# Indirect transfers of a routed mixture, issued by GpSimd in groups of eight with a wait for each group's landing

## What was changed

After every eighth indirect transfer of a scatter, and after every eighth of a gather (four tiles, two choices each), GpSimd waits until the transfers so far have landed, on the semaphore that they count up anyway. 112 scatters and 112 gathers per mixture make 14 + 14 such waits, 56 in all. Nothing else changes.

```diff
 DCH = 2
+BURST = 8
...
     def scatter(self, pool, part):
         for k in range(2):
             pool.wait_ge(self.slotted, 2 * part + k + 1)
             for t in range(self.tiles[part]):
                 pool.indirect_dma_start(self.XD[part], bass.IndirectOffsetOnAxis(self.slot[:, part, k, t:t + 1], 0),
                                         self.XN[part][:, t], None
                                         ).then_inc(self.scattered[part], 16)
+                if t % BURST == BURST - 1:
+                    pool.wait_ge(self.scattered[part], 16 * (k * self.tiles[part] + t + 1))
...
     def gather(self, pool, part):
...
         for t in range(self.tiles[part]):
             for k in range(2):
                 pool.indirect_dma_start(self.GY[part][:, k, t], None, self.YD[part][0:self.units[part] * UNIT * BS],
                                         bass.IndirectOffsetOnAxis(self.slot[:, part, k, t:t + 1], 0)
                                         ).then_inc(self.gathered[part * 4 + t // (TH // 4)], 16)
+            if t % (BURST // 2) == BURST // 2 - 1:
+                pool.wait_ge(self.gathered[part * 4 + t // (TH // 4)], 16 * 2 * (t % (TH // 4) + 1))
```

## What the kernel has to compute

```python
def _L2_ffn_ref(x, gate_w, gate_b, w1, w2, w3):     # L3_ffn is the same function
    logits = jnp.einsum('bsd,de->bse', x, gate_w) + gate_b
    probs = jax.nn.softmax(logits, axis=-1)
    top_probs, top_idx = jax.lax.top_k(probs, 2)
    top_probs = top_probs / jnp.sum(top_probs, axis=-1, keepdims=True)
    dispatch = jnp.sum(jax.nn.one_hot(top_idx, n_experts, dtype=x.dtype) * top_probs[..., None], axis=-2)
    h1 = jnp.einsum('bsd,edh->bseh', x, w1)
    h2 = jnp.einsum('bsd,edh->bseh', x, w2)
    hidden = jax.nn.silu(h1) * h2
    expert_out = jnp.einsum('bseh,eho->bseo', hidden, w3)
    return jnp.einsum('bseo,bse->bso', expert_out, dispatch)

# reference: the layers in order
x = _L0_conv_ref(x, ...)                      # position term
x = x + _L1_conv_ref(_gn(x), ...)             # linear attention and depthwise convolution
t = _to_tokens(x)
t = t + _L2_attn_ref(_ln_t(t), ...)           # causal pooling
t = t + _L2_ffn_ref(_ln_t(t), ...)            # mixture 1
t = t + _L3_attn_ref(_ln_t(t), ...)           # linear layer
t = t + _L3_ffn_ref(_ln_t(t), ...)            # mixture 2
x = _from_tokens(t, x)
```

## The kernel as it stood

| what | value |
|---|---|
| time, median of 3 runs | 987.47 us (987.31 to 989.38) |
| profiled execution: its own time | 995.25 us |
| profiled execution: its span | 993.2 us |
| PE (TensorE) busy | 672.5 us, 68% |
| DVE (VectorE) busy | 567.9 us, 57% |
| POOL (GpSimd) busy | 514.3 us, 52% |
| ACT (ScalarE) busy | 288.1 us, 29% |
| DMA queue of GpSimd's transfers (software_dynamic) | 14336 packets, 14.71 MB, 6.3% of the 16 engines |
| chain that ended last | POOL gy L1089 5%, issue 2%, the rest below 1% each |

### One profiled run, no edit

How to read it: one execution, slowest core, us unless ns; L and a number is a source line. 1 busy time by engine, 2 the same in 40 slices (tenths; PEclk the granted TensorE clock), 3 DMA queues, 4 the chain that set the end, 5 groups by cost and what they waited for, 6 DMA issues and landing times. The chain is left out here.

```text
span 993.2 us, 13626 instructions
## 1 busy us (share of the span) xinstructions
PE 672.5 (68%) x4275; PEld 480.2 (48%) x4275; DVE 567.9 (57%) x1050; ACT 288.1 (29%) x556; POOL 514.3 (52%) x494
## 2 busy tenths in 40 slices
PE   3887957213459899799718963299438997950894
PEld 2786954213412388687613443234326776840222
DVE  6477673688776433353576658755483543530685
ACT  1354325111313333353320121201214533520232
POOL 1063240431777776077257741777117724774774
PEclk9998987555569875797957985589756976985897
DMA  4000921000701033344371100000003433530813
GB/s 123 6 1 3 286 85 22 0 1 3 197 24 46 30 97 85 85 105 103 86 120 30 26 17 1 26 26 27 7 3 94 129 82 86 128 86 17 191 26 101
DMA packets 83784, 64.89 MB, mean 65 GB/s; under 512 B 24342, under 2 KB 71270, under 8 KB 83716
## 3 DMA queue, kind: packets, MB, share of 16 engines
q1 hardware_dynamic: 67944, 48.90, 19.7%
q0 software_dynamic: 14336, 14.71, 6.3%
q10 hardware_dynamic: 1435, 0.40, 0.2%
HBM read 36.57 MB, written 27.39 MB: 64 GB/s over the span
## 5 line engine op out<-in xcount | busy, mean ns | idle before, releaser
L1089 POOL DMA_INDIRECT gy<-blocks_y,L_ffnslot x224 | 220.3, 984 | 152.8 <-issue 67.4
L1077 POOL DMA_INDIRECT blocks_x<-L_ffnlxm,L_ffnslot x112 | 111.7, 997 | 104.7 <-DVE L_ffnslot L1433 71.2
L1077 POOL DMA_INDIRECT blocks_x<-L_ffnmxm,L_ffnslot x112 | 115.7, 1033 | 72.1 <-DVE L_ffnslot L1433 38.2
L1460 DVE TENSOR_TENSOR L_ffnhid<-L_ffngate,L_ffnps 128x512 f32<-128x512 f32 x88 | 60.5, 688 | 140.6 <-ACT L_ffngate L1345 140.6
L1287 PE MATMUL L_ffnps<-L_ffnxc,L_ffnwr 64*128 64x128 f32 x1408 | 125.8, 329 | 0.1
L1287 PEld LDWEIGHTS L_ffnps<-L_ffnxc,L_ffnwr 64*128 64x128 f32 x1408 | 106.6, 228 | 18.4 <-issue 18.1
L1300 PE MATMUL L_ffnps<-WR,L_ffnhid 128*128 x704 | 113.8, 313 | 1.8 <-DVE L_ffnhid L1460 1.8
L1300 PEld LDWEIGHTS L_ffnps<-WR,L_ffnhid 128*128 128x128 f32 x704 | 101.0, 221 | 14.4 <-issue 6.6
L1680 PE MATMUL l_ps<-l_vg,l_pwb 128*128 128x512 f32 x128 | 68.3, 626 | 0.5 <-DVE l_vg L1792 0.5
L1792 DVE SCALAR_TENSOR_TENSOR l_vg<-l_ps,lw_bv,l_gain 128x512 f32<-128x512 f32 x64 | 44.7, 746 | 36.0 <-PE l_ps L1669 35.9
L1338 ACT COPY L_ffnxc<-L_ffnps 128x256 f32<-128x256 f32 x88 | 32.7, 372 | 108.7 <-PE L_ffnps L1273 107.9
(11 more groups left out here) (310 smaller groups left out, 1258.5 us busy)
## 6 DMA issues: line engine op xcount, KB each, us to landing
L_ffnxb<-blocks_x SPq DMA_DIRECT2D x88, 128.0 KB, 2.4
blocks_y<-L_ffnyb SPq DMA_DIRECT2D x176, 64.0 KB
L_ffndbc<-shares SPq DMA_DIRECT2D x32, 256.0 KB, 8.6
blocks_x<-zeros SPq DMA_DIRECT2D x2, 3072.0 KB, 18.3
WR<-in_L_ffn_w SPq DMA_DIRECT2D x10, 512.0 KB, 10.3
gy<-blocks_y,L_ffnslot POOLq DMA_INDIRECT x224, 2.5
Xc<-in_x SPq DMA_DIRECT2D x4, 512.0 KB, 8.0
out_x<-o_y SPq DMA_DIRECT2D x8, 256.0 KB, 3.1
```

What stands on the lines that cost most here:

```text
L1077: pool.indirect_dma_start(self.XD[part], bass.IndirectOffsetOnAxis(self.slot[:, part, k, t:t + 1], 0), self.XN[part][:, t], None).then_inc ...
L1089: pool.indirect_dma_start(self.GY[part][:, k, t], None, self.YD[part][0:self.units[part] * UNIT * BS], bass.IndirectOffsetOnAxis(self.slot ...
L1460: dve.tensor_tensor(self.hid[:, n % 2].rearrange("p b h c -> p h b c"), self.gate[:, n % 2].rearrange(parts, c=P), ps[:, bank:bank + 2, BS ...
```

## Forecast, written ahead of the run

GpSimd's queue of indirect transfers was taken to bound mixture 2's gather and the last stage, with slack elsewhere. Bubbles of 15 + 10 + 2 = 27 us on 987.5 us gave 1014 us, between 1004 and 1026.

## On the chip

Slower: a run takes 3.8% more time than it did.

The changed kernel is slower: the ratio of its time to that of the kernel before is 1.0375, 95% interval 1.0322 to 1.0429. On the 988.38 us of the kernel before in these runs that is 37 us more (32 to 42); on the 987.47 us of the first table it is 1024.5 us. The ratio compares the fast executions of either kernel, so it is not that of the medians over all ten, 1028.3 and 988.4 us.

A forecast was written before the change was run, and what follows sets the result against it.

The forecast's parts named there:

- The price of one wait: After each group of eight, GpSimd idles until landing: 1.6 us per gather group, up to 2.2; 1.2 to 1.6 per scatter.
- The gather of mixture 2: Eight groups of gathers on the path, where GpSimd's queue makes mixture 2 end late: 13 to 17 us, 15 in the sum.
- The last stage: Five gather groups on the path, the sixth wait coinciding with a landing VectorE needs: 9 to 12 us, 10 in the sum.
- the step that failed: Mixture 1's scatters: 14 bubbles of 1.4 us add 20 us, just hidden between 393.4 us and the block loads at 416.8 us.
- The linear stage: Scatter ends 14 us ahead of the barrier, eight bubbles add 11 us: up to 7 us lost, 2 in the sum.
- The way to the other side: Draining each group removes the issue gap, returning 34 us on the two bound stretches: 980 us; chance of faster 0.02.
- if: Linear stage: if GpSimd needs some 10 us after its last transfer to reach a barrier, the bubbles cost up to 7 us.

## Review

### Why the prediction was right in direction and range, and 10 us short in its sum

The forecast was 1014 us (1004 to 1026), 27 us slower; measured were 37 us (ratio 1.0375, 1.0322 to 1.0429).

**The main cause.** Each group of eight leaves GpSimd idle until the last of its transfers has landed, and in four places nothing hides that idle time. By the traces the gather of mixture 2, up to the next stage, grew from 91.3 to 103.8 us, the last stage from 73.7 to 86.2 us, and the linear stage from 213.6 to 220.0 us; in mixture 1 TensorE waits for the scatter. With the 14 waits of mixture 2's gathers alone the kernel took 1014.4 us beside 991.4 us for the kernel before, and exactly the first two stretches grew; with the other 42 alone it took 1003.1 us, and exactly the other two places grew; with only the 20 waits of mixture 1's gathers and of mixture 2's second scatter it took 991.9 us, and no stretch grew. These are medians of four executions that spread over 19 to 42 us, so it is the stretches that rule out a cost per wait, wherever it stands. A loss by TensorE's clock does not account for the growth of stretches in which TensorE sat idle 38 us.

**The price of one wait: right, and a little high.** The forecast took 1.6 to 2.2 us for a gather's bubble (a landing of 3 us gives 2.1 by its own terms), 1.2 to 1.6 us for a scatter's. The gap after a group is 1.7 to 1.9 us for most gathers and 1.44 us for most scatters, less the 0.30 us that stood there before: 1.45 and 1.14 us. The landing it waits for takes 2.5 and 2.1 us from its issue. What was too high is the step from the landing to the next transfer: the forecast took 0.3 us for an issue and 0.1 us to wake, and the traces have 0.26 to 0.27 us for both. The Trainium skill, DMA: Bandwidth & Descriptors, section Anatomy of one DMA — SWDGE (gpsimd) path, puts a transfer issued by GpSimd at a fixed 2.0 us, most of it until the last write is confirmed, and bytes over 436 GB/s; for 32 KB that is an estimate of 2.1 us. The scatters' median agrees with it, the gathers' lies 0.4 us above. In the kernel before, the next transfer is issued 1.25 us after the last one and the rest of its landing time is hidden; a wait lays it open once per group.

**The gather of mixture 2: 12.4 us for a forecast 13 to 17.** GpSimd sets the end of that stage, seven bubbles add 10.8 us, and the wait at the end another 1.6 us.

**The last stage: right path, one bubble mis-sized.** Five bubbles were forecast at 9 to 12 us; the stage grew by 12.6 us. Four of them are 1.5 to 2.0 us, the first is 7.1 us (a gap of 7.45 us, less 0.30); the five sum to 13.6 us, and some 1 us came back as transfers and the last landing took a little less. The first eight gathers land 8.1 us after issue (median) while the DMA engines are 93% busy, mostly with SyncE's 16 loads of 256 KB. The forecast named these loads but took at most 3 us for a landing, under the 3.8 us maximum that the trace of the kernel before shows; that trace has no landing at all for the first 16 gathers of this stage, so the loaded ones were not in it. With these loads held until the first group had landed the first gap was 1.65 us, and the second, beside the loads, 7.53 us: the loads cause it, and the bubble is not removed by moving them by one group. The Trainium skill, DMA: Bandwidth & Descriptors, section Queues, rings and completion order, says that a DMA engine takes turns between the queues that have work for it, a packet at a time. No run here shows the turns themselves; the trace shows that a transfer with a usual landing of 2.5 us takes 8 us beside the loads of another queue.

**Mixture 1: the step that failed.** The forecast called 14 bubbles of 20 us there "just hidden", as the last scatter was 23 us ahead of the loads that need it. The sum was nearly right (the scatters end at 416.4 us, 22.1 us later), the slack was not. It was read from one execution, in which TensorE ran part 0's blocks at a granted clock of 0.66 and was ready for part 1's at 415.0 us. In the other executions it was ready at 407.1 us (waits in mixture 2's gathers alone), 408.1, 409.0, 409.1, and at 397.1 us where it was granted 0.86; twice, at 0.57, only at 420.3 and 422.7 us. The scatter is now a floor at about 417 us under the start of part 1, and what it costs depends on the clock: TensorE's idle time there was 10.6, 20.7, 4.6 and 11.3 us in the four traces that have these waits with groups of eight, 4.5 to 4.7 us in the three without. The mean difference is 7.2 us, where the forecast had none. That is a mean of four traces; with these 14 waits alone the measured ratio was 1.015 with an interval of 0.982 to 1.049, which does not fix the size. In the two profiles that stand side by side the floor can't be told from the clock: part 1 began at 419.6 and 419.7 us, and the later end of mixture 1 (512.9 for 502.3 us) came from part 1's blocks at a lower clock (0.74 for 0.86 over the same 72 us). A late TensorE has a price of its own, which the forecast did not see either: mixture 1's gather starts only when part 0's results are stored. In the trace of the changed kernel with the last stage's loads held back, where part 0 was finished at 422.7 us, that gather with its waits reached the barrier last, and VectorE idled 6.5 us there in place of 1.7 us. So the waits in mixture 1's gather are hidden in most executions, and not in all.

**The linear stage: right mechanism, weighted too low.** The forecast gave up to 7 us and put 2 into the sum. The stage grew by 6.4 us in the changed kernel, and by 6.4 to 6.9 us in all three traces that have waits of eight in its scatter. The scatter ends at 721.4 us, VectorE is done at 723.6 us, and the next stage starts at 732.9 us, since GpSimd reaches the barrier 11 us after its last transfer. Against the three other traces without waits in that scatter (212.1 to 212.7 us) the stage grew by 7 to 8 us: in the profile of the kernel before VectorE itself was about 2 us slower there.

**The sum.** 12.4 + 12.6 + 6.4 us from the stretches of the two profiles and 7.2 us from mixture 1 make 38.6 us, for 37 us measured (32 to 42). The forecast had 15 + 10 + 2 + 0. The closeness is in part chance: the 7.2 us are a mean over other executions, and the two profiles differ by 10.6 us in mixture 1.

**The way to the other side.** The forecast's rival was that transfers outstanding cost GpSimd its issue gap and the 10 us ahead of a barrier. The gap within a group stays 0.30 us, and from the end of mixture 2's last gather to the next stage's first it takes 12.7 us in place of 11.1 us: longer by the wait for landing, not shorter. Most of it is a DRAIN of GpSimd's sequencer that takes 9.20 us even when it starts after the last landing. No part of that rival holds.

### What to carry to other kernels

A wait for landing costs the time from issue to landing, less one issue interval (1.25 us here), plus the 0.27 us from the landing to the next issue, once per group and on the issuing engine; price it only in those stages where that engine's queue, and not another engine, reaches the barrier or the consumer last. Slack that is read from one trace is slack at that execution's clock: where the other side of the race is TensorE, ask when it would be ready at a better clock before calling a delay hidden. Look for how many transfers a trace has a landing before taking its longest landing as a bound. And look at what else is on the DMA engines when a group is waited for, as one group beside a burst of large loads cost as much as four or five others.

### What the runs showed of the hardware that was not expected

- GpSimd reaches a barrier some 11 us after its last indirect transfer, whether the transfers have landed or not. Without a wait for the last group the idle time from the end of the last gather of mixture 2 to GpSimd's first instruction after the barrier was 11.1 us in each of the four traces that lack it; with it 12.7 to 12.8 us in the four that have it. The time lies in the DRAIN of GpSimd's sequencer at the stage's end. With the wait it starts after the last landing and takes 9.20 us; without the wait it ends 9.2 us after the end of the last gather. In the four stages before mixture 1, which have no indirect transfers, it ends within 0.1 us of GpSimd's last instruction, and at the end of the last stage it takes 4.0 us after the last landing. Why it takes this long stays open. The forecast had this lag only as an "if".
- The landing of a 32 KB indirect gather went from a median of 2.5 us to 8.1 us (4.4 to 8.7) while the DMA engines were 93% busy, mostly with another queue. It is not peculiar to these loads: beside those of the next expert weights at the start of the linear stage (engines 97% busy) the first group's gap was 7.68 us, with slack there. GpSimd's own pace did not show it: without waits the gathers of the last stage were issued with gaps of 0.30 us throughout.
- TensorE's granted clock in the same blocks of mixture 1's part 0 ranged from 0.57 to 0.86 between executions (0.5 is 1.2 GHz, 1 is 2.4 GHz), and moved the end of that part between 397 and 423 us.
